# Picking the edge type coefficients on VectorE, four octets at a time

## The chip, the cores and the metric

The kernel runs on one core of one Trainium2 chip. The engines are named as in the profile: PE (TensorE, the matrix products; PEld is its weight load), DVE (VectorE), ACT (ScalarE), POOL (GpSimd) and SP (SyncE, which issues DMAs). The metric is the device time of one execution in microseconds (us); the number compared is the median of the runs.

## The reference, cut to what matters

```
xn = layernorm(x)                                   # x is 3125 x 256
W = einsum('rb,bio->rio', comp, basis)              # 8 relations from 4 bases
h_all = einsum('ni,rio->nro', xn, W)
msgs = h_all[src, edge_type]                        # 50000 edges
agg = segment_sum(msgs, dst, num_segments=3125)
...
x = x + layernorm(gelu(agg + xn @ loop_w + h_bias + xn)) + mix(xn)
x = x + ffn(layernorm(x))                           # one of 32 experts per row
```

The weight of an edge for base b is comp[edge_type, b], one of eight rows of four numbers. The kernel doesn't form the messages: it adds the source rows xn[src] into an accumulator for each destination and base, weighted with these numbers, and multiplies by the four bases afterwards. "mix" is a softmax over the nodes of the keys xn @ W_k, with a batch norm behind it.

## The kernel before, in words

**Prologue.** x comes in as 25 tiles of 128 rows, in five groups of five, loaded by SP. For each group DVE takes the statistics (BN_STATS L1089, BN_AGGR L1092), ACT takes the square root (L585), DVE inverts it and normalises two tiles (L1103, TENSOR_SCALAR) while ACT normalises three (L588). The order on DVE is written out: statistics of group g + 1 stand ahead of the normalisation of group g. SP stores each normalised group to DRAM as xn_d (L452, L454), then loads the weights. PE turns the normalised tiles (L747) and ACT copies them out as xnt (L579). POOL meanwhile makes constants and clears the accumulator acc_raw (L522), apart from its first 3200 columns.

**Type coefficients.** Those 3200 columns are borrowed: ACT's queue loads the edge types there, each row eight times over (L571, 1600 KB). DVE compares them with each partition's relation (L1115) into a bf16 one-hot and splits the coefficients into three bf16 parts (L1116 to L1123). PE multiplies both (L760, 75 products), ACT copies the results to wts (L596), the table of four coefficients for every edge, and DVE clears the borrowed columns (L1158). DVE also makes the bounds of the destination windows from the destinations; SP stores and reloads them in five small DMAs (L441 to L446).

**Edge loop.** The edges, sorted by destination, go in 49 octets of 8 x 128. POOL gathers 8 slots of source rows from xn_d (L531, one indirect DMA for each slot); a slot is gathered again when PE has multiplied with its last contents. DVE builds for each half octet a hit matrix (L1141) and from it wmat, the hits times the coefficients wts (L1151). PE multiplies the gathered rows with wmat (L783), in four quarters of two slots, and DVE adds the products into the accumulator (L1178). DVE's order in an octet is: load of base rows, add(quarter 0), hit, add(1), wmat, the first half of the piece, add(2), hit, add(3), wmat, the second half of the piece; hits and wmats are those of the next octet.

**Pieces.** Beside the edges each octet carries a piece of other work, in an order written out in edge_schedule (L377). Octets 0 to 5 are "max": after each quarter PE multiplies 256 columns of xnt with the keys' weights (key_max, L790), and DVE reduces two of these products to their maxima in each half (L1186). A product two keys later needs the bank that the reduce frees, so the second-half reduces release the first key of the next octet. Octet 6 ends the maxima and makes the shift, 7 to 19 do the softmax sums, 20 to 22 (small_a, small_b, small_c) the mix's batch norm, 23 to 48 (chain) the basis products and the second layer norm of finished rows. The router and the experts follow.

Between prologue and loop DVE adds the identity to loop_w (L1164) and checks the reach of the windows (L1334 to L1343), and PE waits for all 14 weight loads, turns the router's weights (L767) and begins.

The functions that the diff touches:

Of the kernel before, what the change touches and what calls it, by code (L numbers as in the profile page):

```python
# [37 lines left out]
TG = P // R  # L38
TC = ETAB // TG
CB = 512 // (TG * B)  # L40
# [60 lines left out]
def gps_layer(nc, x, src_t, type_rows, dst_t, dst_rows, basis, comp, loop_w, h_bias, ln_gamma, ln_beta,  # L101
              w_qk, b_qk, w_v, b_v, bn_gamma, bn_beta, router_w, router_b, w1_t, b1_t, w2_t, relation_of,
              group_mask, out):
    with ExitStack() as ctx:
# [29 lines left out]
        comp_rep = sb("comp_rep", [P, B])  # L134
        comp_diag = sb("comp_diag", [P, TG, B])
        comp3 = sb("comp3", [P, 3, TG * B], BF16)
        rel_of = sb("rel_of", [P, 1])
# [3 lines left out]
        type_g = acc_raw[:, 0:TC * P].bitcast(I32)  # L141
        type_hot = gath_flat[:, 0:TC * P // 2].bitcast(BF16)
# [97 lines left out]
        hot_ready = sem("hot_ready")  # L240
        wts_mult = sem("wts_mult")
        wts_ready = sem("wts_ready")
# [185 lines left out]
        def _(sp):  # L428
# [11 lines left out]
            sp.wait_ge(bounds_ready, 1)  # L440
            sp.dma_start(bounds_d[0, :].rearrange("(r g) -> r g", g=WROW), low[:, :]).then_inc(bounds_stored, 16)  # L441
            sp.dma_start(bounds_d[1, :].rearrange("(r g) -> r g", g=WROW), span[:, :]).then_inc(bounds_stored, 16)
            sp.wait_ge(bounds_stored, 32)
            sp.dma_start(base_bc, bounds_d[0:1, :].to_broadcast([P, NWIN])).then_inc(bounds_loaded, 16)
            sp.dma_start(base_row[:, :], bounds_d[0:1, :]).then_inc(bounds_loaded, 16)
            sp.dma_start(span_row[:, :], bounds_d[1:2, :]).then_inc(bounds_loaded, 16)  # L446
# [8 lines left out]
            for dst, frm in ((wk[:, :, :], w_qk[1].rearrange("(k p) f -> p k f", p=P)),  # L455
                             (cmat[:, :, 0:D], loop_w.rearrange("(k p) f -> p k f", p=P)),
# [36 lines left out]
        def _(pool):  # L493
# [27 lines left out]

            g.memset(acc_raw[:, TC * P:], 0.0).then_inc(acc_zeroed, 1)  # L522

# [42 lines left out]
        def _(act):  # L566
            s = nc.scalar
            act.dma_start(comp_diag[:, :, :], group_mask).then_inc(types_loaded, 16)
            act.dma_start(rel_of[:, :], relation_of).then_inc(types_loaded, 16)
            act.dma_start(comp_rep[:, :], comp.rearrange("(a r) b -> a r b", a=1).to_broadcast([TG, R, B])).then_inc(types_loaded, 16)  # L570
            act.dma_start(type_g, type_rows.rearrange("(g a c) e -> g a (c e)", g=TG, a=1).to_broadcast([TG, R, TC * P])).then_inc(types_loaded, 16)  # L571
            act.dma_start(dst_i[:, :], dst_t).then_inc(tables_loaded, 16)
            act.dma_start(src_i[:, :], src_t).then_inc(tables_loaded, 16)
            act.wait_ge(eps_made, 1)
# [18 lines left out]
            for n, c in enumerate(range(0, TC, CB)):  # L593
                w = min(CB, TC - c)
                act.wait_ge(wts_mult, n + 1)
                s.copy(wts[:, :, :].rearrange("p b (g c) -> p c g b", g=TG)[:, c:c + w, :, :],  # L596
                       ps_edge[n][:, 0:w * TG * B].rearrange("p (c g b) -> p c g b", c=w, b=B)).then_inc(wts_ready, 1)
            for g in range(1, GROUPS):
                for w in pairs_within(g):
                    xnt_out(w)  # L600
# [961 lines left out]
```

## Time and profile before

| | |
|---|---|
| runs | 813.52, 817.85 and 817.92 us, median 817.85 |
| profiled execution | 812.98 us, span 811.2, mean granted clock 0.858 |
| PE busy | 602.1 us (74%) |
| DVE busy | 384.3 us (47%) |
| ACT busy | 164.6 us (20%) |
| POOL busy | 459.9 us (57%) |

Busy shares are means over the whole span. The program has three stretches: the prologue until the first gather at 47.63 us, the 49 octets, and the router and experts after them. A timeline row gives the start, the duration, the engine, the line, the operation with its output and inputs, how many instructions it joins, and in brackets the idle time ahead of it with what ended it.

### The profile page before, as it was taken

The page shows a single profiled execution, that of the slowest core. Times are in us where ns is not written, and L with a number is a line of the kernel's source. Part 1 is how long each engine was busy: PE and PEld are TensorE (multiplying, and loading weights), DVE is VectorE, ACT ScalarE, POOL GpSimd, SP SyncE. Part 2 cuts the span into 40 slices and gives each one's busy share as a digit, 9 for nine tenths or more (in the row PEclk, how much of TensorE's full clock was granted, in tenths as well). Part 3 has the DMA queues.
Part 4 walks back from the last instruction along what each step waited for, and adds up shares of the span by engine and source line. Part 5 has one row for each costly group of instructions (what it writes and reads, how often), then busy time and mean ns, then how long its engine had stood idle before and what let it go on. Part 6 is the DMA issues. An engine that isn't in the chain of part 4 may idle for free.

```text
span 811.2 us, 11322 instructions
## 1 busy us (share of the span) xinstructions
PE 602.1 (74%) x3205; PEld 490.1 (60%) x3205; DVE 384.3 (47%) x1269; ACT 164.6 (20%) x345; POOL 459.9 (57%) x464
## 2 busy tenths in 40 slices
PE   0357777897888875989999779979999822268783
PEld 0347666675776664768777567767777511266662
DVE  2834444323333245447666554664566638013443
ACT  0450000000000011022333221231323500144410
POOL 9146667666766666666676666666675004700254
PEclk9988888898998887999999897988999955579965
DMA  8563233233333343334434433343343073700011
GB/s 208 183 170 91 86 90 97 85 94 90 91 91 88 96 136 111 91 110 125 129 111 126 128 104 114 109 129 108 113 125 111 30 229 95 210 14 2 27 73 60
DMA packets 41832, 86.83 MB, mean 107 GB/s; under 512 B 11234, under 2 KB 23332, under 8 KB 41445
## 3 DMA queue, kind: packets, MB, share of 16 engines
q0 software_dynamic: 22576, 61.01, 26.0%
q1 hardware_dynamic: 18326, 22.95, 9.0%
q10 hardware_dynamic: 864, 2.08, 1.2%
q8 instruction: 30, 0.49, 0.3%
q14 instruction: 36, 0.29, 0.1%
HBM read 73.21 MB, written 12.80 MB: 106 GB/s over the span
## 4 chain that ended last, share of the span: by engine, by line
PE 50%; another core or an unknown queue 22%; DVE 8%; issue 8%; DMA 3%; ACT 3%; POOL 2%; ACTq 2%; SPq 1%; DVEq 1%; POOLq 0%
PE ps L783 19%; PE ps L825 10%; PE ps L814 6%; PE ps L1036 4%; PE ps L1045 2%; PE ps L802 2%; DMA both<-in_x 2%; PE ps L797 2%; PE ps L847 1%; PE ps L837 1%; PE ps L848 1%; POOL gath L531 1%; ACTq L424 1%; PE ps L815 1%
## 5 line engine op out<-in xcount | busy, mean ns | idle before, releaser
L531 POOL DMA_INDIRECT gath<-xn_d,src_i x392 | 388.5, 991 | 211.1 <-issue 93.2
L783 PE MATMUL ps<-wmat,gath 128*128 128x144 f32 x1568 | 256.3, 311 | 13.1 <-DMA gath<-xn_d,src_i 4.3
L783 PEld LDWEIGHTS ps<-wmat,gath 128*128 128x128 f32 x1568 | 233.0, 207 | 34.2 <-issue 10.1
L1178 DVE TENSOR_TENSOR acc_raw<-acc_raw,ps 128x144 f32 x392 | 101.6, 300 | 279.7 <-PE ps L783 177.9
L1151 DVE TENSOR_TENSOR wmat<-hit,wts 128x576 f32<-128x576 f32 x100 | 75.1, 751 | 0.1
L561 POOL DMA_INDIRECT out<-acc_raw,inv_i x25 | 25.1, 1005 | 69.3 <-DVE acc_raw L1501 62.7
L1510 DVE SCALAR_TENSOR_TENSOR acc_raw<-ps,wts,acc_raw 128x256 f32 x56 | 27.0, 481 | 73.8 <-PE ps L1045 65.0
L556 POOL DMA_INDIRECT both<-rows_d,inv_i x25 | 24.2, 970 | 63.3 <-DVE inv_i L1464 56.0
L1036 PE MATMUL ps<-acc_raw,gath 128*64 x224 | 37.3, 337 | 28.1 <-ACT acc_raw L715 23.7
L1036 PEld LDWEIGHTS ps<-acc_raw,gath 128*64 128x64 f32 x224 | 33.2, 174 | 34.0 <-issue 34.0
L814 PE MATMUL ps<-cmat,both 128*128 128x512 f32 (+1 forms) x100 | 52.3, 649 | 0.0
L825 PE MATMUL ps<-wk_et,acc_raw 128*128 128x256 f32 (+1 forms) x200 | 52.0, 385 | 0.0
L825 PE MATMUL ps<-wq_wv,acc_raw 128*128 128x256 f32 (+1 forms) x200 | 51.5, 382 | 0.0
L802 PE MATMUL ps<-both,wk_et 128*128 128x257 f32 (+1 forms) x100 | 34.0, 473 | 19.8 <-ACT wk_et L618 14.7
L790 PE MATMUL ps<-both,wk_et 128*128 128x256 f32 (+1 forms) x104 | 31.8, 435 | 17.3 <-DVE top L1186 17.3
L825 PEld LDWEIGHTS ps<-wq_wv,acc_raw 128*128 128x128 f32 (+1 forms) x200 | 36.2, 189 | 4.6
L1045 PE MATMUL ps<-acc_raw,gath 65*128 x112 | 33.2, 448 | 6.5 <-ACT gath L726 4.6
L825 PEld LDWEIGHTS ps<-wk_et,acc_raw 128*128 128x128 f32 (+1 forms) x200 | 34.4, 189 | 3.6 <-issue 0.4
L802 PEld LDWEIGHTS ps<-both,wk_et 128*128 128x128 f32 (+1 forms) x100 | 21.4, 234 | 24.5 <-ACT wk_et L618 15.8
L837 PE MATMUL ps<-ident,both 128*128 128x128 f32 (+1 forms) x50 | 11.2, 309 | 32.8 <-issue 17.4
L618 ACT ACTIVATE wk_et<-ps 128x256 f32<-128x256 f32 x24 | 9.1, 384 | 128.3 <-remote 65.5
L747 PE MATMUL ps<-ident,both 128*128 128x128 f32 x50 | 9.8, 352 | 32.3 <-DVEq L1105 23.7
(189 smaller groups left out, 637.2 us busy)
## 6 DMA issues: line engine op xcount, KB each, us to landing
gath<-xn_d,src_i POOLq DMA_INDIRECT x392
rows_d<-both SPq DMA_DIRECT2D x24, 256.0 KB
both<-in_x SPq DMA_DIRECT2D x24, 128.0 KB
both<-in_x SPq DMA_DIRECT2D x4, 640.0 KB, 18.6
xn_d<-both SPq DMA_DIRECT2D x4, 640.0 KB
acc_raw<-in_w_t SPq DMA_DIRECT2D x1, 2080.0 KB
acc_raw<-in_w_t SPq DMA_DIRECT2D x1, 2048.0 KB, 7.4
acc_raw<-in_type_rows ACTq DMA_DIRECT2D x1, 1600.0 KB, 18.2
```

What stands on the lines that cost most here:

```text
L531: g.indirect_dma_start(gath[:, k, :], None, xn_d, bass.IndirectOffsetOnAxis(ap=src_i[:, OCT * q + k:OCT * q + k + 1], axis=0)).then_inc(ga ...
L561: g.indirect_dma_start(out, bass.IndirectOffsetOnAxis(ap=inv_i[0:n, t:t + 1], axis=0), f_ys[0:n, t * D:(t + 1) * D], None).then_inc(f_stor ...
L783: ins = t_.matmul(ps_edge[quarter][:, m * B * WIN:(m + 1) * B * WIN], gath[:, k, m * P:(m + 1) * P], wmat[:, k, :, :].rearrange("p b w -> ...
L790: ins = t_.matmul(ps_mix[m][:, 0:n], wk[:, k, m * P:(m + 1) * P], xnt[:, k, ds(first, n)], start=k == 0, stop=k == KD - 1)
L802: ins = t_.matmul(ps_sum[m][:, 0:D + 1], et[0:n, j, m * P:(m + 1) * P], tile, start=start, stop=stop)
L814: t_.matmul(bank, xnt[:, k, P * t:P * t + n], cmat[:, k, :], start=k == 0, stop=False)
L825: ins = t_.matmul(ps_mix[t % 2][0:n, 0:D], acc[:, f, t * P:t * P + n], basis_sb[m][:, b, :], start=False, stop=f == KD * B - 1, skip_group ...
L1036: ins = t_.matmul(ps[4 + g % 2][0:H, f * P:(f + 1) * P], f_w[:, g % 2, f, k * H:(k + 1) * H], xts[:, ds(tiles[f] * D + k * P, P)], start=k ...
L1045: t_.matmul(ps[g % 2 * 2 + f // 2][:, f % 2 * D:(f % 2 + 1) * D], f_hts[:, g % 2, f, :], w2_sb[:, ds(experts[f] * D, D)], start=True, stop ...
L1151: d.tensor_tensor(wmat[:, half * w:half * w + w, :, :], hit[:, :, :].unsqueeze(2).to_broadcast([P, w, B, WIN]), wts[:, :, cut].rearrange(" ...
L1178: d.tensor_tensor(place, place, ps_edge[w][:, m * B * WIN:(m + 1) * B * WIN].rearrange("p (b w) -> p b w", w=WIN), ALU.add).then_inc(added, 1)
L1510: d.scalar_tensor_tensor(place, ps[g % 2 * 2 + f // 2][:, f % 2 * D:(f % 2 + 1) * D], limit[:, p:p + 1], place, ALU.min, ALU.max).then_inc ...
```

## The change

The types are loaded once, as 128 x 400 (an edge to a partition and a column), and the 8 x 4 coefficients once for each partition. DVE picks the coefficients for four octets in three instructions: compare the types with 0 to 7, multiply with the coefficients in the order base, relation, and sum over the relations. The first pick stands in the prologue, after the statistics of the first group; the other twelve stand in octets 0 to 11, behind the second wmat. The one-hot, the products of PE and the copies of ACT are gone, nothing borrows the accumulator, and POOL clears all of it. The bounds' five DMAs move from SP's queue to ACT's. The transposed x is copied out by ACT in its loop over the groups, from four PSUM banks instead of two. PE's waits for weights move to where each is used; the router's transpose moves to small_c (octet 22), the identity to small_b (octet 21), and the check of the windows' reach to octet 0.

```diff
@@ SP @@
-            sp.wait_ge(bounds_ready, 1)
-            sp.dma_start(bounds_d[0, :].rearrange("(r g) -> r g", g=WROW), low[:, :]).then_inc(bounds_stored, 16)
...
-            for dst, frm in ((wk[:, :, :], w_qk[1].rearrange("(k p) f -> p k f", p=P)),
-                             (cmat[:, :, 0:D], loop_w.rearrange("(k p) f -> p k f", p=P)),
+            sp.dma_start(wk[:, :, :], w_qk[1].rearrange("(k p) f -> p k f", p=P)).then_inc(wk_loaded, 16)
+            for dst, frm in ((cmat[:, :, 0:D], loop_w.rearrange("(k p) f -> p k f", p=P)),
...
@@ POOL @@
-            g.memset(acc_raw[:, TC * P:], 0.0).then_inc(acc_zeroed, 1)
+            g.memset(acc_raw[:, :], 0.0).then_inc(acc_zeroed, 1)
...
@@ ACT @@
-            act.dma_start(comp_diag[:, :, :], group_mask).then_inc(types_loaded, 16)
...
-            act.dma_start(type_g, type_rows.rearrange("(g a c) e -> g a (c e)", g=TG, a=1).to_broadcast([TG, R, TC * P])).then_inc(types_loaded, 16)
+            act.dma_start(comp_bc[:, :], comp.rearrange("(a r) b -> a (r b)", a=1).to_broadcast([P, R * B])).then_inc(types_loaded, 16)
+            act.dma_start(type_i[:, :], type_t).then_inc(types_loaded, 16)
...
+            act.wait_ge(bounds_ready, 1)
...
+            act.wait_ge(bounds_stored, 32)
...
-                       ps_mix[w % 2][:, :].rearrange("p (k n) -> p k n", k=KD)[:, :, 0:n]).then_inc(xnt_ready, 1)
+                       ps[4 + w % 4][:, :].rearrange("p (k n) -> p k n", k=KD)[:, :, 0:n]).then_inc(xnt_ready, 1)
...
-                if g == 1:
+                if g >= 1:
                     for w in pairs_within(g - 1):
                         xnt_out(w)
...
-                s.copy(wts[:, :, :].rearrange("p b (g c) -> p c g b", g=TG)[:, c:c + w, :, :],
...
@@ PE @@
-                    pe.wait_ge(hot_ready, 3)
...
-                                ins = t_.matmul(ps_edge[n][:, (c - c0) * TG * B:(c - c0 + 1) * TG * B], type_hot[:, c * P:(c + 1) * P],
...
-            pe.wait_ge(weights_loaded, 16 * 14)
...
             def key_max(m, first, n):
+                pe.wait_ge(wk_loaded, 16)
+                pe.wait_ge(xnt_ready, PAIRS + 1)
...
+                elif beside == "small_c" and quarter == 0:
+                    pe.wait_ge(bn_ready, 2)
+                    turn_router()
...
@@ DVE @@
+            def pick_weights(j):
+
+                a, b = j * TQ * OCT, min((j + 1) * TQ * OCT, ETAB)
+                n = b - a
...
+                at = v_own.mark(d.tensor_tensor(is_type[:, 0:n, :], type_i[:, a:b].unsqueeze(2).to_broadcast([P, n, R]),
+                                                iota[:, 0:R].unsqueeze(1).to_broadcast([P, n, R]), ALU.is_equal))
+                own(at)
+                at = v_own.mark(d.tensor_tensor(picked[:, 0:n, :, :], is_type[:, 0:n, :].unsqueeze(2).to_broadcast([P, n, B, R]),
+                                                comp_bc[:, :].rearrange("p (r b) -> p b r", b=B).unsqueeze(1).to_broadcast([P, n, B, R]), ALU.mult))
+                own(at)
+                d.tensor_reduce(wts[:, :, a:b].rearrange("p b t -> p t b"), picked[:, 0:n, :, :], AX.X, ALU.add).then_inc(wts_made, 1)
...
-                if g == 2:
-
-                    v.wait_ge(types_loaded, 64)
-                    d.tensor_scalar(type_hot, type_g, rel_of[:, :], None, ALU.is_equal).then_inc(hot_ready, 1)
...
+                    pick_weights(0)
...
-            d.memset(acc_raw[:, 0:TC * P].bitcast(BF16), 0.0).then_inc(acc_zeroed, 1)
...
                 elif beside == "small_b":
 
+                    add_identity()
                     v.wait_ge(lam_mult, 1)
...
                 add_edges(q, 1, bases)
+                if TQ * (q + 1) * OCT < ETAB:
+                    pick_weights(q + 1)
+                if q == 0:
+                    check_reach()
                 if beside == "max":
                     reduce_max(2 * i + 1, 0, 2 * P)
                     reduce_max(2 * i + 1, 1, 2 * P)
```

Three places in the order of the instructions follow, with the lines of each kernel. DVE in the prologue, before: the end of the second group's normalisation and the type block behind it (gath holds the one-hot).

```order
L1101 SCALAR_TENSOR_TENSOR nmr<-mv,rstd 128x5 [waits v_own]
L1103 TENSOR_SCALAR both<-both,mv,rstd 128x256 x2
L1115 TENSOR_SCALAR gath<-acc_raw,rel_of 128x3200 [waits v_own,types_loaded]
L1116 TENSOR_TENSOR comp_diag<-comp_diag,comp_rep 128x64
L1120 CAST comp<-comp_diag 128x64 [waits hot_ready]
L1123 TENSOR_TENSOR comp_diag<-comp_diag,comp 128x64 [waits v_own]
```

And now, from the first pick to the first normalisation:

```order
L1102 TENSOR_TENSOR is_type<-type_i,iota 128x256 [waits v_own,types_loaded,consts_made]
L1105 TENSOR_TENSOR picked<-is_type,comp_bc 128x1024 [waits v_own]
L1108 TENSOR_REDUCE wts<-picked 128x32x4 [waits v_own]
L1078 BN_STATS stats<-both 128x6 [waits x_loaded1]
L1078 BN_STATS stats<-both 128x6 x4
L1081 BN_AGGR mv<-stats 128x2 [waits v_own]
L1081 BN_AGGR mv<-stats 128x2 x4
L1088 RECIPROCAL rstd<-rstd 128x5 [waits v_own,std_ready]
L1090 SCALAR_TENSOR_TENSOR nmr<-mv,rstd 128x5 [waits v_own]
L1092 TENSOR_SCALAR both<-both,mv,rstd 128x256 x2
```

The type block between the groups is gone, and a pick stands between the first two groups' statistics.

ACT, before: from the last group's square root to the router's copy.

```order
L585 ACTIVATE rstd<-mv,eps_col 128x5 [waits var_ready]
L588 ACTIVATE both<-both,nmr,rstd 128x256 [waits rstd_ready]
L588 ACTIVATE both<-both,nmr,rstd 128x256 x2
L596 COPY wts<-ps 128x8x16x4 [waits wts_mult] x3
L596 COPY wts<-ps 128x16x4 [waits wts_mult]
L579 COPY both<-ps 128x2x256 [waits turned] x10
L579 COPY both<-ps 128x2x128 [waits turned]
L602 COPY rwt<-ps 128x64 [waits rwt_turned]
```

And now, from the copies ahead of the last group:

```order
L571 COPY both<-ps 128x2x256 [waits turned] x2
L577 ACTIVATE rstd<-mv,eps_col 128x5 [waits var_ready]
L580 ACTIVATE both<-both,nmr,rstd 128x256 [waits rstd_ready]
L580 ACTIVATE both<-both,nmr,rstd 128x256 x2
L571 COPY both<-ps 128x2x256 [waits turned] x5
L571 COPY both<-ps 128x2x128 [waits turned]
```

The copies to wts are gone, and copies of the transposed x (both holds xnt) stand ahead of a group's square root.

DVE at the end of octet 0, before: from the last add to the next octet's load.

```order
L1178 TENSOR_TENSOR acc_raw<-acc_raw,ps 128x4x36
L1151 TENSOR_TENSOR wmat<-hit,wts 128x576 [waits hit_built,multiplied]
L1186 TENSOR_REDUCE top<-ps 128x1 [waits max_mult] x2
L424 TENSOR_LOAD base_row
L424 ISA x8
```

And now:

```order
L1172 TENSOR_TENSOR acc_raw<-acc_raw,ps 128x4x36
L1144 TENSOR_TENSOR wmat<-hit,wts 128x576 [waits hit_built,wts_made,multiplied]
L1102 TENSOR_TENSOR is_type<-type_i,iota 128x256 [waits wts_made]
L1105 TENSOR_TENSOR picked<-is_type,comp_bc 128x1024 [waits v_own]
L1108 TENSOR_REDUCE wts<-picked 128x32x4 [waits v_own]
L1251 TENSOR_REDUCE high<-span_row 1x1
L1253 TENSOR_SCALAR wide<-high 1x1 [waits v_own]
L1254 TENSOR_TENSOR reach<-base_row,reach 1x104
L1256 TENSOR_REDUCE late<-reach 1x1 [waits v_own]
L1258 TENSOR_SCALAR late<-late 1x1 [waits v_own]
L1260 TENSOR_TENSOR flag<-late,wide 1x1 [waits v_own]
L1180 TENSOR_REDUCE top<-ps 128x1 [waits max_mult] x2
```

Nine instructions stand between the last weight build and the last two maxima; in octets 1 to 11 it is the first three of them.

## Rows read from the trace of the kernel before

**Rows 1.** Timeline of POOL, 4 to 25 us: start, duration, engine, line, operation, count.
```profile
4.32 18.77 POOL L522 MEMSET acc_raw<- 128x22400 f32 x1
```

**Rows 2.** Source L1103: count, ns min/median/max, first and last start us, forms.
```profile
L1103 DVE TENSOR_SCALAR both<-both,mv,rstd x10: 396/408/2111, 21.1 to 39.4; 128x256 f32<-128x256 f32 x10
```

**Rows 3.** Timeline of DVE, 20 to 47 us.
```profile
27.24 1.89 DVE L1115 TENSOR_SCALAR gath<-acc_raw,rel_of 128x3200 bf16<-128x3200 int32 x1
...
30.61 1.73 DVE L1089 BATCH_NORM_STATS2 stats<-both 128x6 f32<-128x256 f32 x5
```

**Rows 4.** Waits of DVE, 0 to 50 us: us in total, times, longest us.
```profile
DVE stats L1089 <- DMA both<-in_x: 10.6, 2, 8.1
```

**Rows 5.** Timeline of ACT, 20 to 48 us.
```profile
39.16 1.58 ACT L588 ACTIVATE both<-both,nmr,rstd 128x256 f32<-128x256 f32 x3 [0.46 <-DVE nmr L1101]
```

**Rows 6.** ACT by line and shape, whole span: count, busy us, mean ns, idle before.
```profile
L579 ACT COPY both<-ps 128x512 f32<-128x512 f32 x12 | 6.9, 589 | 2.2 <-PE ps L747 1.7
L596 ACT COPY wts<-ps 128x512 f32<-128x512 f32 x3 | 2.7, 1045 | 0.0
```

**Rows 7.** Waits of SP's queue, 0 to 60 us.
```profile
SPq L444 <- DMA bounds_d<-span: 5.5, 1, 5.5
```

**Rows 8.** Timeline of POOL: the first gathers of octets 0, 1, 2 and 48, one held.
```profile
47.63 1.16 POOL L531 DMA_INDIRECT gath<-xn_d,src_i  x1 [24.54 <-DMA xn_d<-both]
...
57.87 0.95 POOL L531 DMA_INDIRECT gath<-xn_d,src_i  x1 [0.30 <-issue]
...
62.67 1.34 POOL L531 DMA_INDIRECT gath<-xn_d,src_i  x1 [0.30 <-issue]
...
70.03 0.95 POOL L531 DMA_INDIRECT gath<-xn_d,src_i  x1 [0.31 <-PE ps L783]
...
612.13 0.94 POOL L531 DMA_INDIRECT gath<-xn_d,src_i  x1 [1.29 <-PE ps L783]
```

**Rows 9.** DVE by line and shape, whole span.
```profile
L1151 DVE TENSOR_TENSOR wmat<-hit,wts 128x576 f32<-128x576 f32 x100 | 75.1, 751 | 0.1
L1501 DVE TENSOR_TENSOR acc_raw<-acc_raw,both 128x256 f32<-128x256 f32 x24 | 10.2, 427 | 0.8
L1424 DVE TENSOR_TENSOR gath<-wts,both 128x800 f32<-128x800 f32 x1 | 1.0, 991 | 0.0
L1426 DVE TENSOR_REDUCE rel<-gath 128x25 f32<-128x800 f32 x1 | 1.0, 987 | 0.0
```

**Rows 10.** Timeline of DVE, 53 to 84 us: the check, octets 0 and 1.
```profile
53.18 0.35 DVE L1334 TENSOR_REDUCE high<-span_row 1x1 int32<-1x200 int32 x1 [0.35 <-issue]
...
54.37 0.15 DVE L1343 TENSOR_TENSOR flag<-late,wide 1x1 int32<-1x1 int32 x1
...
62.44 0.75 DVE L1151 TENSOR_TENSOR wmat<-hit,wts 128x576 f32<-128x576 f32 x1
...
67.72 0.52 DVE L1178 TENSOR_TENSOR acc_raw<-acc_raw,ps 128x144 f32 x2 [2.04 <-PE ps L783]
...
78.65 0.74 DVE L1186 TENSOR_REDUCE top<-ps 128x1 f32<-128x256 f32 x2
```

**Rows 11.** Timeline of PE, 66 to 90 us: keys at the octets' turn.
```profile
69.80 1.03 PE L790 MATMUL ps<-both,wk_et 128*128 128x256 f32 x4
...
79.12 1.13 PE L790 MATMUL ps<-both,wk_et 128*128 128x256 f32 x4
...
86.97 2.08 PE L790 MATMUL ps<-both,wk_et 128*128 128x256 f32 x4 [3.90 <-DVE top L1186]
```

**Rows 12.** Waits of PE, 54 to 147 us.
```profile
PE ps L790 <- DVE top L1186: 17.3, 6, 5.4
```

**Rows 13.** Timeline of DVE, 300 to 316 us: the batch norm's last rows.
```profile
311.52 0.64 DVE L1313 TENSOR_SCALAR both<-both,bn_col 128x256 f32<-128x256 f32 x2
```

**Rows 14.** Timeline of PE, 300 to 316 us: edges and product of octet 22.
```profile
311.03 2.26 PE L783 MATMUL ps<-wmat,gath 128*128 128x144 f32 x8 [0.50 <-DMA gath<-xn_d,src_i]
313.08 2.50 PE L881 MATMUL ps<-both 128*128 128x256 f32 x8
```

More of the change, by code:

```diff
@@ L934, in piece @@
                     pe.wait_ge(m_copied, 1)
+                    pe.wait_ge(loopw_ready, 1)
+                    pe.wait_ge(rwt_ready, 1)
             def chain(q, quarter):
@@ L1157, in _, with add_identity @@
                 build_weights(0, half)
-            d.memset(acc_raw[:, 0:TC * P].bitcast(BF16), 0.0).then_inc(acc_zeroed, 1)
-            for k in range(KD):
-                blockk = cmat[:, k, k * P:(k + 1) * P]
-                if k == 0:
-                    v.wait_ge(weights_loaded, 16 * 14)
-                at = v_own.mark(d.tensor_tensor(blockk, blockk, ident[:, :], ALU.add))
-            own(at)
-            v.sem_inc(loopw_ready, 1)
-            v.wait_ge(acc_zeroed, 2)
+            def add_identity():
+                for k in range(KD):
+                    blockk = cmat[:, k, k * P:(k + 1) * P]
+                    if k == 0:
+                        v.wait_ge(weights_loaded, 16 * 13)
+                    at = v_own.mark(d.tensor_tensor(blockk, blockk, ident[:, :], ALU.add))
+                own(at)
+                v.sem_inc(loopw_ready, 1)
+            v.wait_ge(acc_zeroed, 1)
             v.sem_inc(added, 4 * KD)
@@ L1253, in split3, with check_reach @@
                 return d.tensor_copy(parts[:, 0:ncol, 2], rest[:, 1, 0:ncol])
+            def check_reach():
+                at = v_own.mark(d.tensor_reduce(high[0:1, 0:1], span_row[:, :], AX.X, ALU.max))
+                own(at)
+                v_own.mark(d.tensor_scalar(wide[:, :], high[0:1, 0:1], float(WIN - 1), None, ALU.is_gt))
+                at = v_own.mark(d.tensor_tensor(reach[:, :], base_row[0:1, CHAIN0 * OCT // PAIR:NOCT * OCT // PAIR], reach[:, :], ALU.subtract))
+                own(at)
+                at = v_own.mark(d.tensor_reduce(late[:, 0:1], reach[:, :], AX.X, ALU.min))
+                own(at)
+                at = v_own.mark(d.tensor_scalar(late[:, 1:2], late[:, 0:1], 0.0, None, ALU.is_lt))
+                own(at)
+                d.tensor_tensor(flag[:, :], late[:, 1:2], wide[:, :], ALU.max).then_inc(flag_ready, 1)
             def octet(q, beside, i):
@@ L1331, in octet @@
                     d.tensor_copy(bias3[:, :], ps_sum[1][0:3, :]).then_inc(bias_ready, 1)
-            at = v_own.mark(d.tensor_reduce(high[0:1, 0:1], span_row[:, :], AX.X, ALU.max))
-            own(at)
-            v_own.mark(d.tensor_scalar(wide[:, :], high[0:1, 0:1], float(WIN - 1), None, ALU.is_gt))
-            at = v_own.mark(d.tensor_tensor(reach[:, :], base_row[0:1, CHAIN0 * OCT // PAIR:NOCT * OCT // PAIR], reach[:, :], ALU.subtract))
-            own(at)
-            at = v_own.mark(d.tensor_reduce(late[:, 0:1], reach[:, :], AX.X, ALU.min))
-            own(at)
-            at = v_own.mark(d.tensor_scalar(late[:, 1:2], late[:, 0:1], 0.0, None, ALU.is_lt))
-            own(at)
-            d.tensor_tensor(flag[:, :], late[:, 1:2], wide[:, :], ALU.max).then_inc(flag_ready, 1)
             edge_schedule(octet)
```

107 lines of the change are left out of this document (41 added, 66 removed).

## Prediction

> **What bounds the kernel now.** I read the views in the order in which the program runs. First the timeline of the engines before the first gather, since POOL's gathers can't start until the normalised x is stored. What is to be seen: POOL clears the accumulator in one memset, from 4.32 us for 18.77 us, so until 23.09 [rows 1]. DVE's normalisation L1103 has a median of 408 ns, but its first one, begun at 21.1, lasted 2111 ns, to 23.2 [rows 2]. It ended with the memset, and I read that as DVE's tensor_scalar held by POOL's memset; the other forms of DVE went on beside it. From there the layer norm runs through DVE and ACT to the last ACT activations, 39.16 + 1.58 = 40.74 [rows 5], and the first gather goes 6.9 us later, at 47.63 [rows 8].
>
> Then the gathers themselves. The first of octet 0 starts at 47.63 and the last octet's first at 612.13 [rows 8], so 48 octets at (612.13 - 47.63)/48 = 11.76 us. One gather takes 0.95 us with 0.30 of issue ahead of it [rows 8], eight of them 8 x 1.25 = 10.0, which leaves about 1.7 us an octet in which POOL waits for PE to free a slot. So POOL's issue sets the pace almost alone, and DVE and PE matter only where they use up more than this 1.7.
>
> Third, the octets in which the change adds work to DVE. In octets 0 to 6 PE waits for DVE's maxima, 17.3 us in 6 waits [rows 12]. DVE's last reduce of an octet releases key 0 of the next one: reduce 78.65 to 79.39, key at 79.12 without a wait, and after that PE stands idle 3.90 us before 86.97, where the first reduce of that octet releases it [rows 10, 11]. After that idle stretch a key takes 2.08 us, not 1.13 [rows 11]: PE came back at about half its speed.
>
> **The prologue: the cover of the long memset.** The memset now covers 25,600 columns, not 22,400: 18.77 x 25600/22400 = 21.45 us, to 25.77, or 2.68 later than before [rows 1]. DVE reaches its first normalisation before that in either kernel, so it ends some 2.7 us later (bounds: 0 if the hold were chance, 2.7 by the memset's length). Removed behind it is the block of the type comparison, 27.24 to 30.61 = 3.37 us on DVE [rows 3]. DVE alone would gain 3.37 - 2.68 = 0.7 us. But ACT now turns out the transposed x between the groups: 2, 3 and 2 copies ahead of the third, fourth and fifth group's square root where there were 2, 0 and 0, at 589 ns each [rows 6]. A group of ACT is then three activations, 1.58 [rows 5], and up to three copies, 1.8, which with the square root makes it as full as DVE's group; I let two copies, 1.2 us, come through to the end. Sum: -0.7 + 1.2 = about **+0.4** at the first gather (0 to +2, the upper end if PE transposes at half speed and ACT has to wait for it).
>
> What else goes there is free by its cover: the 75 bf16 products of PE, ACT's scattered copies into wts (3 x 1045 ns [rows 6]) and DVE's own memset all lie between the last activation and the first gather, where everything waits for the store of xn anyway. The 1600 KB load of types shared the queues with x, and DVE waited up to 8.1 us for the second group of x [rows 4]; but an earlier x only makes DVE arrive earlier at the same memset, so I put it at nothing while the hold stands. The five bounds transfers move from SP, where one wait took 5.5 us [rows 7], to ACT's queue ahead of its first square root; ACT is held there as long, and its first activations can't run before the statistics of the second group are done: nothing. The first pick, three DVE instructions, stands after the first group's statistics, in the wait for x [rows 4]: nothing.
>
> **The price of a pick.** Three DVE instructions for four octets. The comparison, 128x256, as L1501: 0.43 us. The product, 128x1024: L1424 took 991 ns for 800 columns, so 1.23 us by columns. The sum, 1024 read: L1426 took 987 ns for 800, so 1.22 [rows 9]. Together **2.9 us**. The product reads the table of coefficients at a step of 16 bytes. ACT's copies to a scattered place took 1045 ns against 589 for plain ones of the same 512 columns [rows 6]: if that factor of 1.8 held on DVE's read, the product would cost 2.2 and the pick 3.9. I take 2.9, since L1151 (576 columns, 751 ns [rows 9]) also reads its weights at a stride and shows 1.30 ns a column, near L1424's 1.24; upper bound 3.9. The Trainium skill, page "SBUF — State Buffer", section "Specifications (TRN2)", says that lines of 16 bytes need two hits each for the full rate, and a step of 16 bytes gives one: by that rule the product would be nearer 2.4 us and the pick 4.1. No row here reads at this step in the inner loop.
>
> **Twelve picks in octets 0 to 11**, 12 x 2.9 = 35 us of DVE, behind the octet's last weight build. In octets 7 to 11 DVE mostly adds edges and builds weights, 8 x 0.26 + 2 x 0.3 + 2 x 0.75 = 4.2 us [rows 9, 10] of 11.76 (a hit I take at 0.3, as an add): the pick falls in its idle time, nothing. In octets 0 to 5 the pick stands ahead of the octet's last two reduces, so it delays the next octet's key 0 and the edges behind that on PE.
> - Octet 0: the last adds came at 67.72, and check_reach, which ran at 53.18 to 54.52 under the wait for the weights, now stands here too [rows 10]. The reduce comes 2.9 + 1.34 = 4.2 us later, and key 0 of octet 1 was at 69.80 [rows 11]. About half is covered by waits that DVE had afterwards: **+2** (0 to +4).
> - Octets 1 to 5: where PE had the 3.90 us idle ahead of its next release, 2.9 are hidden; where key 0 came behind an octet at half speed, about 1 comes through in some: **+1** in all (0 to +5).
> - Octet 6: one copy for the shift stands behind the pick; keys 0.7 later, hidden: 0.
>
> **Later.** The router's transpose now makes PE wait for the batch norm's rows ahead of the second quarter of octet 22: PE began these edges at 311.03 and the product with them at 313.08, DVE's last batch-norm rows ended at 311.52 + 0.64 = 312.16 [rows 13, 14], and add_identity puts 0.5 more ahead of them on DVE. **+1** (0 to +2, as POOL's 1.7 takes up some). Nothing changes in the chain stage and the tail.
>
> **Sum**: 0.4 + 2 + 1 + 1 = +4.4 on the profiled execution's 812.98, so 817.4. The median of the runs shown, 817.85, stands 4.9 above that execution; the forecast for a median is 817.85 + 4.4, about **822 us**.
>
> **Rivals.**
> - *The hold isn't one* (the other side: faster). If the first L1103 was long by chance, or the memset lets DVE through, then DVE runs on when x arrives: 2.1 us of hold and 3.4 of comparison go, and x comes up to 8.1 earlier without the 1600 KB; taking half of that, 2.1 + 3.4 + 4 = 9.5 us. 822 - 0.4 - 9.5 = about **812** with the octets' cost, **808** where the octets hide it. It decides if DVE's first L1103 runs at 0.4 us before 25. For it: only one of ten was long. Against it: that one ended within 0.2 us of the memset [rows 1, 2].
> - *The pick costs 4 us and PE falls to half speed* (slower). A max octet is a chain of DVE and PE: adds and builds 4.2, four reduces 1.5, two keys that DVE waits for 2 x 1.03 [rows 10, 11] and the pick, 10.7 us with one of 2.9; with 4 it is 11.8, the loop's 11.76, and then POOL's slack is gone, PE idles longer at each reduce, and keys take 2.08, not 1.13 [rows 11]. Some 2 us an octet in six octets: +12, **830 us**. For it: the 16-byte step. Against it: L1151's rate.
> - *A gather that starts under a long DVE product is held.* The gather at 62.67 took 1.34 us, and a weight build had begun at 62.44 [rows 8, 10]; others take 0.95. The product lasts 1.2, not 0.75, so up to 0.6 more in each of 12 octets, taken up by POOL's 1.7 or not: 0 to +7, **825** with half. The Trainium skill, "SBUF — State Buffer", section "Who interferes with whom", infers that a tensor_tensor does not hold POOL's making of descriptors; by that rule this rival is nothing, while the row points to a short hold.
>
> **Chances.** Forecast 0.54; the faster rival 0.16; the 4 us pick 0.22; held gathers 0.08. Range **807 to 833**: it takes in the faster rival's 808 and the slower one's 830, and leaves out some 0.2 at its ends. A run can be told from the one before at about 1%, 8.2 us: faster means below 809.7, slower above 826. Faster: 0.6 of the first rival, 0.10, and a little of the forecast's spread, 0.03: 0.13. Slower: 0.8 of the 4 us pick, 0.4 of the held gathers and 0.1 of the forecast's own upper end, 0.27. Within 1%: 0.60.
>
> **What would show it.** In the changed profile: POOL's memset at 21.4 us and the first normalisation on DVE ending with it, near 26; the first gather between 47.6 and 50; a pick at 0.43, 1.23 and 1.22; gather starts 11.7 apart from octet 2 on, with octets 0 to 1 about 2 us longer; no longer wait ahead of the second quarter of octet 22 than 2 us. A first gather near 38 would make the sum wrong on the fast side, a product of over 2 us with octets of 13 us on the slow side.

## The result and the profile after

The changed kernel took 826.89 us in the median of 10 runs (821.62 to 832.01), the kernel before 815.97 in the median of 10 (812.39 to 817.92), on one chip. The ratio is 1.0146, 95% interval 1.0113 to 1.0179: about 11 us slower. The profiled execution of the changed kernel took 828.88 us, its span 827.1, against 812.98 and 811.2 before.

The prologue first. The timeline of POOL, 3 to 75 us:

```profile
4.32 21.43 POOL L509 MEMSET acc_raw<- 128x25600 f32 x1
48.02 1.15 POOL L518 DMA_INDIRECT gath<-xn_d,src_i  x1 [22.28 <-DMA xn_d<-both]
...
58.24 0.95 POOL L518 DMA_INDIRECT gath<-xn_d,src_i  x1 [0.30 <-PE ps L763]
```

and of DVE, 5 to 100 us, the first two normalised tiles and what follows them:

```profile
18.14 8.07 DVE L1092 TENSOR_SCALAR both<-both,mv,rstd 128x256 f32<-128x256 f32 x2
26.35 1.73 DVE L1078 BATCH_NORM_STATS2 stats<-both 128x6 f32<-128x256 f32 x5
```

The memset is 2.66 us longer than in [rows 1]. DVE came to its first normalisation at 18.14, earlier than the 21.1 of [rows 2], and stayed in it for 8.07 us, until 26.21, half a microsecond after the memset's end at 25.75. The first gather starts 0.39 us later than in [rows 8].

Now the octets. The first gather of octet 6, of the changed kernel and of the kernel before, and the first of octet 48 of the changed kernel (POOL's timelines):

```profile
126.97 0.95 POOL L518 DMA_INDIRECT gath<-xn_d,src_i  x1 [0.30 <-issue]
```

```profile
117.24 0.94 POOL L531 DMA_INDIRECT gath<-xn_d,src_i  x1 [0.79 <-issue]
```

```profile
624.68 0.94 POOL L518 DMA_INDIRECT gath<-xn_d,src_i  x1 [1.17 <-remote]
```

From octet 1 to octet 6 the changed kernel needs 126.97 - 58.24 = 68.7 us, the kernel before 117.24 - 57.87 = 59.4 [rows 8]: 9.4 us more, 13.7 an octet for 11.9. At octet 6 it is 9.7 us behind, at octet 48 624.68 - 612.13 = 12.6, and 11 is the difference of the medians. So most of the loss arises in octets 1 to 5.

There, the three instructions of a pick, by line and shape:

```profile
L1105 DVE TENSOR_TENSOR picked<-is_type,comp_bc 128x1024 f32<-128x1024 f32 x12 | 23.1, 1925 | 0.4
L1108 DVE TENSOR_REDUCE wts<-picked 128x128 f32<-128x1024 f32 x12 | 14.7, 1221 | 0.4
...
L1102 DVE TENSOR_TENSOR is_type<-type_i,iota 128x256 f32<-128x256 int32 x12 | 5.0, 419 | 0.2 <-DVE mv L1081 0.2
```

A pick takes 0.42 + 1.93 + 1.22 = 3.57 us. One turn of the loop in octet 2, DVE's timeline:

```profile
85.74 0.74 DVE L1180 TENSOR_REDUCE top<-ps 128x1 f32<-128x256 f32 x2
...
94.93 0.52 DVE L1172 TENSOR_TENSOR acc_raw<-acc_raw,ps 128x144 f32 x2 [1.11 <-PE ps L763]
95.37 0.75 DVE L1144 TENSOR_TENSOR wmat<-hit,wts 128x576 f32<-128x576 f32 x1
96.04 0.42 DVE L1102 TENSOR_TENSOR is_type<-type_i,iota 128x256 f32<-128x256 int32 x1
96.49 1.91 DVE L1105 TENSOR_TENSOR picked<-is_type,comp_bc 128x1024 f32<-128x1024 f32 x1
98.43 1.22 DVE L1108 TENSOR_REDUCE wts<-picked 128x128 f32<-128x1024 f32 x1
99.57 0.74 DVE L1180 TENSOR_REDUCE top<-ps 128x1 f32<-128x256 f32 x2
```

PE's timeline beside it (the first four from 50 to 100 us, the last from 95 to 105):

```profile
86.21 2.08 PE L772 MATMUL ps<-both,wk_et 128*128 128x256 f32 x4 [3.40 <-DVE top L1180]
88.08 2.13 PE L763 MATMUL ps<-wmat,gath 128*128 128x144 f32 x8
90.00 1.91 PE L772 MATMUL ps<-both,wk_et 128*128 128x256 f32 x4
...
93.65 1.14 PE L763 MATMUL ps<-wmat,gath 128*128 128x144 f32 x8
...
100.04 2.08 PE L772 MATMUL ps<-both,wk_et 128*128 128x256 f32 x4 [3.40 <-DVE top L1180]
```

It closes. PE waits 3.40 us for DVE's reduce, does a key at 86.21 and three quarters of edges with keys until 94.79. DVE, which waited for these edges, adds (94.93), builds (95.37), picks (96.04 to 99.57), reduces, and PE's next key starts at 100.04: 13.83 us for 8.72 of PE, 1.11 of add and build, 3.53 of pick and 0.47 to the key. PE waited in every octet before too, but ahead of an octet's third key, which the first half's reduces release, and 3.90 us only in every second octet. Three of its rows before (PE's timeline, 54 to 130 us):

```profile
75.29 1.13 PE L790 MATMUL ps<-both,wk_et 128*128 128x256 f32 x4 [1.64 <-DVE top L1186]
...
98.62 1.13 PE L790 MATMUL ps<-both,wk_et 128*128 128x256 f32 x4 [1.33 <-DVE top L1186]
...
110.31 2.08 PE L790 MATMUL ps<-both,wk_et 128*128 128x256 f32 x4 [3.90 <-DVE top L1186]
```

Now it waits ahead of every octet's first key, which the reduces behind the pick release (PE's timeline of the changed kernel, 54 to 150 us):

```profile
72.23 2.08 PE L772 MATMUL ps<-both,wk_et 128*128 128x256 f32 x4 [8.13 <-DVE top L1180]
...
113.77 2.08 PE L772 MATMUL ps<-both,wk_et 128*128 128x256 f32 x4 [3.39 <-DVE top L1180]
...
127.46 1.13 PE L772 MATMUL ps<-both,wk_et 128*128 128x256 f32 x4 [3.39 <-DVE top L1180]
```

Behind four of these five waits, 8.13 us and then 3.4 each time, PE comes back at half its speed (2.08, 2.13 and 1.91 where 1.03 and 1.14 are usual); the granted clock from 86.2 to 90.1 us is 0.50, 1.2 GHz. Behind the fifth, at 127.46, it is 1.00. PE waits for the maxima 26.4 us in all, not 17.3 [rows 12]:

```profile
PE ps L772 <- DVE top L1180: 26.4, 6, 8.1
```

In the table by stretch, the octets before octet 6, of the changed kernel and of the one before (length, busy us of PE, PEld, DVE, ACT and POOL, PE's granted clock, DMA share, GB/s):

```profile
54.00:127.00 73.00, 51.73 (x244) 45.96 (x242) 43.70 (x100) 0.00 (x0) 49.27 (x45) 0.76 0.27 78
```

```profile
54.00:117.00 63.00, 46.81 (x244) 42.02 (x244) 26.14 (x83) 0.21 (x1) 41.55 (x43) 0.84 0.31 90
```

DVE is busy 60% there, PE 71%, and neither is full: it is the chain through both that is.

POOL shows another thing. Two of its gathers in octet 3, from its timeline:

```profile
95.47 1.47 POOL L518 DMA_INDIRECT gath<-xn_d,src_i  x1 [0.30 <-issue]
97.24 1.99 POOL L518 DMA_INDIRECT gath<-xn_d,src_i  x1 [0.30 <-issue]
```

The first started under the weight build of 95.37, the second under the product of 96.49; both went on for 0.8 us after that DVE instruction had ended. Others take 0.95. So there were two readings to tell apart: the loop through DVE and PE, in which the pick is a link, and POOL, which loses 1.5 us an octet to held gathers.

### The profile page after: what moved, and what is told of

It reads as the page before. It is cut to its first block, busy times and chain, and to the rows that moved or that the text cites. A ratio compares the mean times of both kernels' runs of the same rounds, so it can differ in the third digit from the quotient of the medians.

```text
span 827.1 us, 11227 instructions
## 1 busy us (share of the span) xinstructions
PE 598.0 (72%) x3130; PEld 486.5 (59%) x3130; DVE 429.1 (52%) x1300; ACT 161.1 (19%) x341; POOL 471.5 (57%) x464
## 4 chain that ended last, share of the span: by engine, by line
PE 49%; DVE 14%; issue 12%; another core or an unknown queue 10%; DMA 4%; ACT 3%; POOL 2%; DVEq 2%; ACTq 1%; POOLq 0%; SPq 0%
PE ps L763 20%; PE ps L807 9%; PE ps L796 5%; PE ps L772 3%; PE ps L1025 3%; DMA gath<-xn_d,src_i 2%; DVE picked L1105 2%; PE ps L1034 2%; DVE wmat L1144 2%; DVE acc_raw L1172 2%; PE ps L829 1%; POOL gath L518 1%; DVEq L418 1%; PE ps L819 1%
## 5 line engine op out<-in xcount | busy, mean ns | idle before, releaser
L518 POOL DMA_INDIRECT gath<-xn_d,src_i x392 | 397.1, 1013 | 212.8 <-issue 89.4
L763 PE MATMUL ps<-wmat,gath 128*128 128x144 f32 x1568 | 259.7, 312 | 28.9 <-DMA gath<-xn_d,src_i 18.7
L1025 PE MATMUL ps<-acc_raw,gath 128*64 x224 | 34.7, 320 | 28.6 <-ACT acc_raw L705 15.4
L772 PE MATMUL ps<-both,wk_et 128*128 128x256 f32 (+1 forms) x104 | 35.6, 478 | 26.4 <-DVE top L1180 26.4
L1025 PEld LDWEIGHTS ps<-acc_raw,gath 128*64 128x64 f32 x224 | 30.9, 165 | 34.0 <-issue 33.9
L784 PE MATMUL ps<-both,wk_et 128*128 128x257 f32 (+1 forms) x100 | 31.8, 448 | 12.9 <-ACT wk_et L607 6.7
L772 PEld LDWEIGHTS ps<-both,wk_et 128*128 128x128 f32 x104 | 23.2, 249 | 30.6 <-DVE top L1180 28.0
L819 PE MATMUL ps<-ident,both 128*128 128x128 f32 (+1 forms) x50 | 10.7, 298 | 36.9 <-issue 19.8
L737 PE MATMUL ps<-ident,both 128*128 128x128 f32 x50 | 11.0, 400 | 32.5 <-DVEq L1094 26.4
```

Of the source, the lines that this page charges most:

```text
L518: g.indirect_dma_start(gath[:, k, :], None, xn_d, bass.IndirectOffsetOnAxis(ap=src_i[:, OCT * q + k:OCT * q + k + 1], axis=0)).then_inc(ga ...
L763: ins = t_.matmul(ps_edge[quarter][:, m * B * WIN:(m + 1) * B * WIN], gath[:, k, m * P:(m + 1) * P], wmat[:, k, :, :].rearrange("p b w -> ...
L772: ins = t_.matmul(ps_mix[m][:, 0:n], wk[:, k, m * P:(m + 1) * P], xnt[:, k, ds(first, n)], start=k == 0, stop=k == KD - 1)
L784: ins = t_.matmul(ps_sum[m][:, 0:D + 1], et[0:n, j, m * P:(m + 1) * P], tile, start=start, stop=stop)
L1025: ins = t_.matmul(ps[4 + g % 2][0:H, f * P:(f + 1) * P], f_w[:, g % 2, f, k * H:(k + 1) * H], xts[:, ds(tiles[f] * D + k * P, P)], start=k ...
```

## The experiments

Ratios are to the kernel before, run beside the variants of a set. It took 827.08 us in the first set of four variants, 824.74 in the second and 815.65 in the third, so times of different sets aren't compared. The first and the third set hold no run of the changed kernel; there its ratio is taken as the 1.0146 above or the 1.0126 of the second set.

### First set: place, price and presence of the pick, and the memset

The pick behind the last maxima:

```diff
                 add_edges(q, 1, bases)
-                if TQ * (q + 1) * OCT < ETAB:
-                    pick_weights(q + 1)
-                if q == 0:
-                    check_reach()
                 if beside == "max":
...
+                if TQ * (q + 1) * OCT < ETAB:
+                    pick_weights(q + 1)
+                if q == 0:
+                    check_reach()
```

> The changed kernel with each pick (and the reach check) moved behind the second half of the octet's piece, so that the last two maxima no longer stand behind it. Theory (a loop of reduce, key, edges, add, weight build and pick sets octets 1 to 5): the pick leaves the loop, octets 1 to 5 return from 13.7 to about 12 us each (first gather of octet 1 to that of octet 6: 59 to 61 us, 68.7 in the changed kernel), and the time comes back by 8 to 10 us to within 0.5% of the kernel before. Rival (POOL loses the time because gathers that start under the long product are held): the product is as long as before, one gather in an octet still takes about 2 us, octets stay at 13 to 13.7 and the time moves by less than 3 us.

Ratio 1.0036 (1.0015 to 1.0058). Octets 1 to 5 took 61.9 us, not 68.7, a little over the 59 to 61 expected. The product was as long as before (1.97 us) and a gather under it too (up to 2.74), so the held gathers alone don't make these octets long. PE's waits for the maxima are back at the figure of [rows 12], beside one of 3.2 us for which the profile shows no releaser:

```profile
PE ps L772 <- DVE top L1180: 17.4, 7, 5.5
```

The coefficients read side by side:

```diff
-   comp_bc[:, :].rearrange("p (r b) -> p b r", b=B).unsqueeze(1).to_broadcast([P, n, B, R])
+   comp_br[:, :, :].unsqueeze(1).to_broadcast([P, n, B, R])
...
+   own(v_own.mark(d.tensor_tensor(comp_br[:, :, :], turned_comp, turned_comp, ALU.max)))
```

> The changed kernel with the coefficients first turned into the order base, relation (one small tensor_tensor on 32 columns in the prologue), so that the product reads them side by side and not at a step of 16 bytes. If the step costs the product its time, it takes 1.2 to 1.3 us in place of 1.91, the loop of octets 1 to 5 gets 0.65 us shorter (about 13.1 each) and the time falls by 3 to 4 us. If the two broadcast inputs or the size cost it, the product stays at 1.9 and nothing moves.

Ratio 1.0040 (1.0017 to 1.0063). By line and shape, the product:

```profile
L1106 DVE TENSOR_TENSOR picked<-is_type,comp_br 128x1024 f32<-128x1024 f32 x12 | 14.7, 1225 | 0.4
```

It is the step of 16 bytes that makes 1225 ns into 1925. Octets 1 to 5 took 63.6 us, 12.7 each, 1.0 less for 0.7 less of pick. Where PE had waited 2.72 us for the reduce, not 3.40, its next key took 1.13 us and not 2.08, so that a shorter pick also saved that turn at half speed.

No picks in the octets (the weights of the edges behind the first four octets are 0.5, so the result is wrong):

```diff
+            own(v_own.mark(d.memset(wts[:, :, TQ * OCT:], 0.5)))
...
-                    pick_weights(q + 1)
+                    v.sem_inc(wts_made, 1)
```

> The changed kernel without the twelve picks of octets 0 to 11 (the table of coefficients behind the first four octets is filled with 0.5 once, after the layer norm, so the weights of later edges are wrong). Theory: octets 1 to 5 fall to 11.7 to 12 us each, and the time to that of the kernel before within 4 us: the picks are the whole loss. If other parts of the change cost (the check in octet 0, the waits of octet 22, the later first gather), more than 4 us over the kernel before remain.

Ratio 0.9986 (0.9964 to 1.0008), octets 1 to 5 in 60.2 us, 12.0 each. The picks are the whole loss; the later first gather (48.05), the check in octet 0 and the moved waits cost nothing that can be seen.

The memset in 16 parts:

```diff
-            g.memset(acc_raw[:, :], 0.0).then_inc(acc_zeroed, 1)
+            for c in range(0, 25600, 1600):
+                g.memset(acc_raw[:, c:c + 1600], 0.0).then_inc(acc_zeroed, 1)
...
```

> The changed kernel with POOL's one memset of 25600 columns cut into 16 of 1600 columns. Theory (DVE's first normalisation is held until a memset that began before it ends): the hold is at most one part, about 1.4 us, the first normalisation ends near 20 in place of 26.2, the layer norm runs on at DVE's and ACT's pace of 3.6 us a group, the first gather starts at 40 to 42 in place of 48.0, and the time falls by 6 to 8 us. Rival (the parts follow each other too closely to let DVE in, or the loads of x end last): the first gather stays above 46 and the time moves by less than 2 us.

A miss between both: the first gather at 45.32, only 2.7 earlier. DVE got in after two parts, and was held again in the second group:

```profile
18.29 2.87 DVE L1093 TENSOR_SCALAR both<-both,mv,rstd 128x256 f32<-128x256 f32 x2
...
23.96 2.98 DVE L1093 TENSOR_SCALAR both<-both,mv,rstd 128x256 f32<-128x256 f32 x2
```

The ratio, 1.0050 (1.0022 to 1.0078), lies under 1.0146, but this set holds no run of the changed kernel, and a gain of 2.7 us explains a third of the difference at most. Octets 1 to 5 took 66.6 us.

### Second set: the picks moved, with a control

The changed kernel itself:

> The changed kernel as it is, on the chip of the runs beside it. If a chip does not change what the picks cost, the ratio is 1.012 to 1.018 again; the chip of the four runs before was slower for every kernel, and if there the changed kernel loses less too, the ratio is nearer 1.006.

Ratio 1.0126 (1.0096 to 1.0155), octets 1 to 5 in 68.0 us: the loss is the same beside a kernel before of 824.74 us.

All picks kept at their price, but out of the octets of the maxima:

```diff
+                if g == 1:
+                    pick_weights(1)
+                    pick_weights(2)
                 if g > 0:
                     normalise(g - 1)
...
             for half in range(2):
                 build_hit(0, half)
                 build_weights(0, half)
+            pick_weights(3)
...
-                if TQ * (q + 1) * OCT < ETAB:
-                    pick_weights(q + 1)
-                if q == 0:
+                if 7 <= q < 7 + 9:
+                    pick_weights(q - 3)
+                if q == 7:
                     check_reach()
```

> The changed kernel with the same picks at the same price, moved out of the octets of the maxima: two stand ahead of the first normalisation (in DVE's hold by the memset), one behind the first weight builds (ahead of the first gather), nine in octets 7 to 15; the reach check stands in octet 7. Theory (the place in the loop of the max octets costs, not DVE's time as such): octets 1 to 5 take 11.7 to 12.1 us each, octets 7 to 15 stay at 11.7 to 11.9, the first gather stays at 48.0, and the time is the kernel before's within 0.4%. Rival (DVE's 35 us or the held gathers cost wherever they stand): the loss moves to octets 7 to 15, which then take over 12.3 us, and the ratio stays over 1.008.

Ratio 1.0033 (1.0015 to 1.0051). Octets 1 to 5 take 60.5 us, octets 7 to 15 11.9 each, the first gather is at 48.11. Three quarters of the loss, 1.0126 - 1.0033 of 1.26%, went by the place alone. The two picks ahead of the first normalisation were free, since DVE came out of the second with the memset still on (its timeline, 15 to 60 us):

```profile
21.69 1.96 DVE L1105 TENSOR_TENSOR picked<-is_type,comp_bc 128x1024 f32<-128x1024 f32 x1
...
25.11 1.10 DVE L1092 TENSOR_SCALAR both<-both,mv,rstd 128x256 f32<-128x256 f32 x2
```

The same with the coefficients side by side (both edits above):

> As the run with the picks moved out of the max octets, with the coefficients also read side by side (product 1.23 us in place of 1.93). Theory: the picks are off the path there, so 0.7 us less of each changes nothing, within 0.2% of the run beside it. Rival (held gathers cost): 0.7 us less hold in each of nine octets gives 3 to 6 us.

Ratio 0.9998 (0.9978 to 1.0017): level with the kernel before, and 0.35% under the run beside it, where the theory allowed 0.2%. The gathers of octets 0 to 11 took 93.9 us together, with the step 99.4. In the profiled executions octet 16, the first behind the last pick, starts 188.5 us after the first gather, with the step 189.3: only 0.8 us of the gain arises where the picks are, and the rest isn't explained. The shorter product holds gathers for less time and also keeps DVE for less, which these two runs don't part. So the rival that fell for octets 1 to 5 may have a share here: with intervals of 0.2% on either ratio, held gathers cost at most some 5 us.

The same with three picks behind the first builds and the memset in 16 parts:

```diff
             for half in range(2):
                 build_hit(0, half)
                 build_weights(0, half)
+            for j in range(1, 4):
+                pick_weights(j)
```

> Side-by-side coefficients, POOL's memset in 16 parts, three picks behind the first weight builds (DVE idles there until the first product), nine in octets 7 to 15. The first gather at 45.3, as in the run with the split memset alone; if that gain of 2.7 us lasts to the end, the time is 2 to 4 us under the run with the picks moved alone and 0.3 to 0.5% under the kernel before. If the picks behind the builds hold the gathers of octet 0 or the loop takes the gain back, no difference.

Ratio 1.0020 (0.9997 to 1.0042), and the first gather at 48.65, not 45.3. The 16 parts kept DVE out to the end of the last one this time:

```profile
18.98 7.82 DVE L1094 TENSOR_SCALAR both<-both,mv,rstd 128x256 f32<-128x256 f32 x2
```

Parts that follow one another without a gap are no way in for DVE; the gain of the run with the memset split alone hung on when DVE came.

### Third set: the hold taken away, and more in the loop

POOL waits between the parts:

```diff
-            g.memset(acc_raw[:, :], 0.0).then_inc(acc_zeroed, 1)
+            g.memset(acc_raw[:, 0:16000], 0.0).then_inc(acc_zeroed, 1)
+            for c in range(4):
+                pool.wait_ge(ln_done, c + 1)
+                g.memset(acc_raw[:, 16000 + c * 2400:16000 + (c + 1) * 2400], 0.0).then_inc(acc_zeroed, 1)
...
```

With it, the picks out of the max octets and side by side:

> Picks out of the max octets (three behind the first weight builds, nine in octets 7 to 15, side-by-side coefficients), and POOL's memset cut so that DVE is never held: 16000 columns at once, done near 17.7, then four parts of 2400 (2.0 us), each started when DVE has finished a group's normalisation and takes 2.6 us of statistics. Theory (the hold costs 7.4 us of the prologue): the first normalisation ends at 19, the first gather starts at 40.5 to 43, octets 1 to 5 take 12 us, and the time is 5 to 7 us under the kernel before, ratio 0.991 to 0.995. Rival (the store and load of xn, or PE's and ACT's transposes, take the gain back; or the loads of x end last): the first gather stays above 45.5, ratio 0.998 or more.

Ratio 0.9925 (0.9896 to 0.9955), 809.68 us for 815.65: faster than both kernels. POOL's timeline, 15 to 45 us:

```profile
4.33 13.43 POOL L510 MEMSET acc_raw<- 128x16000 f32 x1
19.27 2.10 POOL L513 MEMSET acc_raw<- 128x2400 f32 x1 [1.50 <-DVEq L1098]
...
40.95 1.16 POOL L522 DMA_INDIRECT gath<-xn_d,src_i  x1 [8.83 <-DMA xn_d<-both]
```

The first gather starts 7.1 us earlier than in the changed kernel, and octets 1 to 5 take 59.2 us.

The memset cut so in the changed kernel, and nothing else:

> The changed kernel with the memset cut in this way and nothing else. Theory: the first gather moves from 48.0 to 40.5 to 43, octets 1 to 5 stay at 13.7, and all of the gain reaches the end, so the ratio falls from 1.013 to about 1.004 to 1.006. Rival: the picks take part of the gain since the octets' start decides how DVE and PE fall in step; then 1.008 or more.

Ratio 1.0043 (1.0017 to 1.0069), first gather at 42.23, octets 1 to 5 in 68.1 us. The 5.8 us of the prologue arrive at the end (0.4% over for 1.3 to 1.5%), and the loop of the max octets doesn't care.

The kernel before with its memset cut in the same way (13600 columns, then four parts of 2200):

> The kernel before with its memset cut in the same way (13600 columns at once, then four parts of 2200). Its hold was 1.7 us: the first gather moves from 47.6 to about 45.5 to 46, and the time falls by 1 to 2 us, ratio 0.998. If more falls, the hold reached further there than its first normalisation.

Ratio 0.9998 (0.9973 to 1.0023), first gather at 45.95, 1.7 earlier than in [rows 8]. The type block took back some of it, held by a part in its turn, 3.58 us for 1.89 in [rows 3]:

```profile
23.78 3.58 DVE L1118 TENSOR_SCALAR gath<-acc_raw,rel_of 128x3200 bf16<-128x3200 int32 x1 [0.15 <-DVE both L1106]
```

No gain can be told in the time. So of the 5.8 to 7.1 us that such a cut gives in the changed kernel, the kernel before has 1.7: its type block still stands between the groups.

The sum of the pick three times in octets 0 to 5:

```diff
                     pick_weights(q + 1)
+                if beside == "max":
+                    v.wait_ge(wts_made, q + 2)
+                    for twice in range(2):
+                        at = v_own.mark(d.tensor_reduce(wts[:, :, TQ * OCT * (q + 1):TQ * OCT * (q + 2)].rearrange("p b t -> p t b"), picked[:, 0:TQ * OCT, :, :], AX.X, ALU.add))
+                        own(at)
```

> The changed kernel with the last sum of the pick done three times in octets 0 to 5: 2 x 1.22 = 2.44 us more of DVE ahead of the last two maxima, by an operation with one input only. Theory (a loop of reduce, key, edges, add, build and pick): each of octets 1 to 5 grows by about 2.4 us, from 13.7 to 16.1, the time by some 12 us. Rival (the held gathers set these octets): tensor_reduce holds none, so they stay near 14.

Ratio 1.0375 (1.0330 to 1.0421), from two runs. The first gather of octet 8 came 120.3 us after the first of all, 104.0 in the changed kernel: 16.3 us more for 6 x 2.44 = 14.6 of DVE. Octets 1 to 5 took 15.3 each where 16.1 was expected, octets 6 and 7 18.5 and 15.1; from one octet's first key to the next one's, the five turns from octet 1 on took 16.3 us each on PE, 13.5 in the changed kernel. The time that the pick has in these octets goes to the end at least one for one, by an operation under which no gather is held (0.95 us each). By the ratios the loss over the changed kernel is 19 to 20 us, where 12 were expected; what makes the rest isn't shown. PE's wait for the maxima grew with it:

```profile
PE ps L772 <- DVE top L1180: 41.4, 6, 10.7
```

## Why the prediction was right or wrong, step by step

The time lies in the range and the direction is the one forecast, but 826.9 stands nearer to the second rival's 830 than to the 822 of the likeliest case, and the two steps that carried most of the sum missed. In part that is luck: the forecast set out from a median of three runs, 817.85, where ten gave 815.97, and two terms that came smaller or not at all, +2 and +1, stood in for some of one that was too small. The change itself was 10.9 us, not 4.4.

- **The prologue**, +0.4: 0.39 measured. The memset's length (21.45 forecast, 21.43), the first normalisation held to its end, and the copies on ACT (about 1.1 us by DVE's normalisations, 1.2 forecast) came as worked out. The rival in which the hold isn't one fell with the 8.07 us row; the cut memset of the third set shows the other side of it: without a hold the first gather is 5.8 to 7.1 us earlier, where the rival put 9.5.
- **The price of the pick**, 2.9: 3.57 measured. Comparison and sum were right to 0.01 us. The product was mis-sized, 1.23 against 1.93, since I took L1151 [rows 9] for a strided read; it holds one coefficient for a whole run of 36 columns, so its step isn't in the inner loop. Side by side the product takes 1.225, which is L1424's rate. The row that was nearest to the truth was ACT's scattered copy [rows 6], a factor of 1.8; the factor here is 1.57. The Trainium skill's rule of two hits in a line of 16 bytes (page "SBUF — State Buffer", section "Specifications (TRN2)") pointed the right way; the 2.4 us that I worked out by it, a full halving of the rate, was 0.5 above, as my 1.23 was 0.7 below.
- **Octet 0**, +2: nothing at its own end (10.2 us in both kernels); the delay shows a turn later, as octet 1's 13.4 for 12.2.
- **Octets 1 to 5**, +1 (0 to +5): 9.4 measured, 8.1 of it behind octet 1, the step that failed, and past its own upper end. I counted PE's 3.9 us of idle time [rows 11] as cover for the pick. That idle time stands ahead of an octet's third key, and in the other octets it was 1.1 to 1.6 us. In the changed kernel it is gone, so a part of the pick was covered; but PE now idles 3.4 us and more ahead of every first key, behind the pick, and its waits grew by 26.4 - 17.3 = 9.1 us. The sum that would have told it stood in the second rival, 10.7 us of chain for an octet with the short pick. It put in all of DVE's adds and builds, 4.2 us, of which 1.1 stand in the loop, and left out that PE does three quarters of edges between key and add, some of it at half speed: 8.7 us, not the two keys' 2.1. Added around the loop, 8.7 + 1.1 + 3.5 + 0.5 = 13.8 is above the 11.76 at which the gathers ran before, and without the pick 10.3, an estimate from the same rows, is under it. That fits the kernel before and every variant with its picks elsewhere, which run at 11.8 to 12.4.
- **The second rival** had the mechanism (chain, idle PE, half speed) and a condition that was too narrow: its sign was a product of over 2 us with octets of 13, and 1.93 came with 13.7. By the sum above the loop is over the gathers' pace from a pick of some 1.5 us on, which no run tried; with a pick of 2.87 us, side by side, the octets still took 12.7.
- **Octets 6 to 11**, nothing: 1.5 us between the first gathers of octets 6 and 12 (9.7 to 11.3 behind), where DVE was busy 67% of the stretch: small beside six picks of 3.57 us.
- **Octet 22**, +1: PE waited 0.96 us for the batch norm's rows ahead of the router's transpose, as placed, but at octet 24 the changed kernel was 10.7 us behind, less than the 12.0 at octet 22, so it didn't reach the gathers.
- **The held gathers**: real, larger than the row of before showed (1.99 us for one started under the product, not 1.34). With the picks in octets 7 to 15 POOL's waits took them up, at 11.9 us an octet; what they cost beside the loop in octets 1 to 5 isn't separated. The Trainium skill's inference that a tensor_tensor does not hold POOL's making of descriptors (page "SBUF — State Buffer", section "Who interferes with whom") does not hold for these gathers: a gather stayed until 0.8 us after the end of the product, and with a product of 1.23 us it took 1.29.

In the profiled executions the stretch after octet 48 is also 3.3 us longer (202.4 for 199.1). It was between 196.4 and 204.1 in the other variants' executions without an order that follows the edits; I read it as spread from run to run, which isn't shown: the 196.4 is the kernel before with its memset cut, so a share of the change isn't excluded, though the variant without picks had 201.5 and was level.

## What to carry to other kernels

Where an idle engine waits for the engine that gets the added work, its idle time need not cover that work: follow the wait around until it closes, add all of its links, and compare the sum with the pace that now bounds. Work without a due time belongs where that loop isn't: the same picks that cost 1.3% ahead of the maxima cost 0.3% with three of them in the prologue and nine four octets later, and nothing that can be told with the shorter product as well. A long clear on POOL can hold DVE's normalisation; leave a gap that is tied to DVE's progress, as parts without a gap kept it out as long as one piece did in one of two runs.

## What the runs showed of the hardware

- POOL's memset held DVE's two tensor_scalar instructions, 0.73 us together in other groups, for 8.07 us, while statistics, tensor_tensor and tensor_reduce beside it went on. In 16 parts without a gap it held it 2.87 us in one run and 7.82 in another.
- A tensor_tensor on two 128x1024 inputs took 1225 ns with the small one read side by side and 1925 at a step of 16 bytes.
- An indirect gather of 0.95 us took 1.99 when it started under that long product, and up to 2.74 in the variant with the pick behind the maxima.
